# Another order of work inside a quarter of an attention pipeline: scores, projection, transposes, value products

## The diff under test

TensorE's order in a quarter becomes scores, projection, transposes, value products. ScalarE copies the projection out of `work` in the quarter in which it was made (`copy_qk` in 0 and 1, `copy_v` in 3) rather than in the next one, ahead of its exponentials; the copy of the transposes moves from ahead of both exponentials to between them; and the side work at a quarter's start now precedes the copy of the projection. The values get a second buffer. No instruction is added or removed.

```diff
--- before.py
+++ after.py
@@ -1218,7 +1218,7 @@
 
         qk32, qk_sw = al.sb("a1_qk32", [P, 2, 2, S]), al.sb("a1_qk_sw", [P, 2, S])
         qk_hi, qk_lo = al.sb("a1_qk_hi", [P, 2, 2, S], F16), al.sb("a1_qk_lo", [P, 2, 2, S], F16)
-        v32 = al.sb("a1_v32", [P, QT, 2 * HD])
+        v32 = al.sb("a1_v32", [P, 2, QT, 2 * HD])
         neg_max = al.sb("a1_neg_max", [P, QT, 2])
         sums = al.sb("a1_sums", [P, 2, 2, QT])
         rden, rden_T = al.sb("a1_rden", [P, 2, LANE]), al.sb("a1_rden_T", [P, 2, LANE])
@@ -1348,7 +1348,7 @@
                     wait(pe, att_done, u)
                 for h in range(2):
                     d = slice(h * HD, (h + 1) * HD)
-                    mm = pe.matmul(mixed[d, :], v32[:, c, d], pT[:, r, h, c, :], start=(c == 0), stop=(c == QT - 1))
+                    mm = pe.matmul(mixed[d, :], v32[:, r, c, d], pT[:, r, h, c, :], start=(c == 0), stop=(c == QT - 1))
                 mm.then_inc(mix_mm, 1)
 
 
@@ -1433,15 +1433,15 @@
                             scores(b, g, p + 1)
                     elif exists(*after):
                         scores(*after, 0)
-                    if exists(b, g):
-                        for h in range(2):
-                            turn(b, g, p, h)
                     if p < 2 and exists(*then):
                         project_qk(*then, p)
                     if p == 2 and exists(*older):
                         project_out(*older)
                     if p == 3 and exists(b, g):
                         project_v(b, g)
+                    if exists(b, g):
+                        for h in range(2):
+                            turn(b, g, p, h)
                     if exists(*last):
                         mix(*last, p)
                     slot_end(b, QT * g + p)
@@ -1464,21 +1464,20 @@
             def copy_v(b, g):
                 u = b * G + g
                 act.wait_ge(v_mm, u + 1)
-                wait(act, mix_mm, QT * u)
-                act.activation(v32[:, :, :], work[:, :].rearrange("p (i n) -> p i n", i=QT), ACT.Copy
+                wait(act, mix_mm, QT * (u - 1))
+                act.activation(v32[:, g % 2, :, :], work[:, :].rearrange("p (i n) -> p i n", i=QT), ACT.Copy
                                ).then_inc(v_done, 1)
 
-            def exps(b, g, p):
+            def exps(b, g, p, h):
                 u = b * G + g
                 n = QT * u + p
-                for h in range(2):
-                    act.wait_ge(max_done, 2 * n + h + 1)
-                    wait(act, turn_mm, 2 * n + h - 3)
-                    if p == 0 and h == 0:
-                        wait(act, rden_done, u - 1)
-                    act.activation(prob[:, p % 2, h, :], score[(2 * n + h) % 3][:, :], ACT.Exp,
-                                   bias=neg_max[:, p, h:h + 1], scale=-1.0, accum_out=sums[:, g % 2, h, p:p + 1]
-                                   ).then_inc(exp_done, 1)
+                act.wait_ge(max_done, 2 * n + h + 1)
+                wait(act, turn_mm, 2 * n + h - 3)
+                if p == 0 and h == 0:
+                    wait(act, rden_done, u - 1)
+                act.activation(prob[:, p % 2, h, :], score[(2 * n + h) % 3][:, :], ACT.Exp,
+                               bias=neg_max[:, p, h:h + 1], scale=-1.0, accum_out=sums[:, g % 2, h, p:p + 1]
+                               ).then_inc(exp_done, 1)
 
             def copy_p(b, g, p):
                 u = b * G + g
@@ -1564,19 +1563,20 @@
                     normalise(N3, b - 2, range(2 * ((t - 23) // 3), 2 * ((t - 23) // 3) + 2))
 
             def step(b, g):
-                after, then, last = shifted(b, g, 1), shifted(b, g, 2), shifted(b, g, -1)
+                after, then = shifted(b, g, 1), shifted(b, g, 2)
                 for p in range(QT):
-                    if p == 0 and exists(*last):
-                        copy_v(*last)
-                    if p in (1, 2) and exists(*then):
-                        copy_qk(*then, p - 1)
                     slot_start(b, QT * g + p)
+                    if p < 2 and exists(*then):
+                        copy_qk(*then, p)
+                    if p == QT - 1 and exists(b, g):
+                        copy_v(b, g)
+                    ahead = (b, g, p + 1) if p < QT - 1 else (*after, 0)
+                    if exists(*ahead[:2]):
+                        exps(*ahead, 0)
                     if exists(b, g):
                         copy_p(b, g, p)
-                        if p < QT - 1:
-                            exps(b, g, p + 1)
-                        elif exists(*after):
-                            exps(*after, 0)
+                    if exists(*ahead[:2]):
+                        exps(*ahead, 1)
                     if p < 2 and exists(*after):
                         rope_hi(*after, p)
                     slot_end(b, QT * g + p)
@@ -1588,7 +1588,8 @@
                     copy_qk(0, g, m)
             for m in range(2):
                 rope_hi(0, 0, m)
-            exps(0, 0, 0)
+            for h in range(2):
+                exps(0, 0, 0, h)
             all_units(step)
 
         @block.vector
```

## The computation

```python
def _L1_attn_ref(x, qkv_w, out_w, bias_p, bias_a, rope_freqs):
    qkv = (x @ qkv_w.T).reshape(Bb, Ss, 3, H, D)
    q, k, v = ...                      # (B, H, S, D)
    q = _rope(q, c, s)
    k = _rope(k, c, s)
    scores = jnp.einsum('bhqd,bhkd->bhqk', q, k) * SCALE
    dist = jnp.abs(pos[None, :] - pos[:, None])
    kb = -p * jnp.log1p(a * dist)
    attn = jax.nn.softmax(scores + kb[None], axis=-1)
    out = jnp.einsum('bhqk,bhkd->bhqd', attn, v)
    ...
    return out @ out_w.T
...
x = _layernorm(x + _L1_attn_ref(x, ...), axis=-1)
x = _layernorm(x + _L1_ffn_ref(x, L1_ffn_w_gate, L1_ffn_w_up, L1_ffn_w_down), axis=-1)
```

## Where the time went without the edit

| what | value |
|---|---|
| time, median of three runs | 3202.62 us (3201.51 to 3204.23) |
| the profiled execution | 3209.09 us, span 3207.4 us |
| busy share of the span | TensorE matmul 85%, VectorE 66%, GpSimd 63%, ScalarE 60% |
| chain that ended last | TensorE 59% of the span |
| the stage that the change touches | from about 1150 us to the end |

### One profiled run, no edit

The page is one execution under the profiler, slowest core; times in us unless marked ns, Lnnn a source line. Parts: engine busy times, 40 slices in busy tenths (PEclk is TensorE's granted clock), DMA queues, the critical chain, the costliest instruction groups (busy, mean ns, idle before and its releaser), DMA issues.

```text
span 3207.4 us, 63895 instructions
## 1 busy us (share of the span) xinstructions
PE 2719.6 (85%) x19037; PEld 1488.8 (46%) x19038; DVE 2112.3 (66%) x5348; ACT 1932.8 (60%) x4505; POOL 2022.3 (63%) x2001
## 2 busy tenths in 40 slices
PE   1999943008999389999999999999999999999994
PEld 1333322007888235555555555555555555555552
DVE  5799996003333556777777777777776777777762
ACT  1444412005666567777777777777777777777761
POOL 0011110774445488888888888888888888888742
PEclk8898965559999689999999999999999999999995
DMA  4000015111211222222222122222122222221210
GB/s 119 1 1 0 0 33 218 52 50 52 59 56 56 63 57 68 58 63 65 57 57 64 53 67 61 59 64 64 51 64 58 60 67 56 61 64 51 56 41 7
DMA packets 163894, 180.61 MB, mean 56 GB/s; under 512 B 38129, under 2 KB 101553, under 8 KB 162353
## 3 DMA queue, kind: packets, MB, share of 16 engines
q1 hardware_dynamic: 135856, 151.22, 16.6%
q0 software_dynamic: 8192, 16.79, 2.0%
q10 hardware_dynamic: 19584, 9.44, 1.0%
HBM read 74.04 MB, written 36.18 MB: 34 GB/s over the span
## 4 chain that ended last, share of the span: by engine, by line
PE 59%; POOL 3%; issue 1%; ACT 1%; DVE 1%; DMA 1%; SPq 0%; ACTq 0%; POOLq 0%; DVEq 0%
PE a_turned L1339 15%; PE a_mixed L1351 15%; PE a_score L1329 11%; PE a_work L1301 3%; PE a_work L93 2%; PE a_work L95 2%; PE a_work L94 2%; PE tl_side L1373 2%; PE tl_side L1404 1%; PE tl_side L1410 1%; PE tl_side L1366 1%; DMA a_qk_sw<-a_qk 1%; POOL a_qk_lo L1874 0%; POOL a_qk L1868 0%; POOL a_qk L1865 0%
## 5 line engine op out<-in xcount | busy, mean ns | idle before, releaser
L1602 DVE CUSTOM_DVE_ANT_0 a_score<-a_score,a_bias 128x512 f32<-128x512 f32 x1024 | 689.4, 715 | 322.5 <-PE a_score L1329 320.4
L1479 ACT ACTIVATE a_prob<-a_score,a_neg_max 128x512 f32<-128x512 f32 x1024 | 692.0, 685 | 26.8 <-DVE a_neg_max L1602 24.0
L1339 PE MATMUL a_turned<-ident,a_prob 128*128 128x128 f32 x4096 | 560.2, 280 | 0.0
L1488 ACT ACTIVATE a_pT<-a_turned 128x512 f32<-128x512 f32 x512 | 305.8, 597 | 420.4 <-PE a_turned L1339 418.1
L1351 PE MATMUL a_mixed<-a_pT,a_v 128*64 128x512 f32 x2048 | 551.9, 617 | 1.8 <-DVE a_attT L1628 1.6
L1339 PEld LDWEIGHTS a_turned<-ident,a_prob 128*128 128x128 f32 x4096 | 439.2, 141 | 217.5 <-issue 208.9
L1874 POOL TENSOR_TENSOR a_qk_lo<-a_qk,a_qk_hi 128x512 f16<-128x512 f32 x256 | 296.7, 1159 | 237.1 <-ACT a_qk_hi L1495 233.9
L1612 DVE COPY a_pT<-a_turned 128x512 f32<-128x512 f32 x512 | 351.4, 686 | 0.7 <-PE a_turned L1339 0.7
L1865 POOL TENSOR_TENSOR a_qk<-a_qk,a_cc 128x512 f32<-128x512 f32 x256 | 326.7, 1276 | 22.8 <-DMA a_qk_sw<-a_qk 22.3
L1868 POOL TENSOR_TENSOR a_qk<-a_qk,a_qk_sw 128x512 f32<-128x512 f32 x256 | 325.5, 1272 | 20.1
L1866 POOL TENSOR_TENSOR a_qk_sw<-a_qk_sw,a_ss 128x512 f32<-128x512 f32 x256 | 326.7, 1276 | 0.0
(11 more groups left out here) (308 smaller groups left out, 6266.5 us busy)
## 6 DMA issues: line engine op xcount, KB each, us to landing
a_qk_sw<-a_qk SPq DMA_DIRECT2D x1024, 64.0 KB
a_rden_bc<-a_rden_rows SPq DMA_DIRECT2D x256, 128.0 KB
moe_rows<-moe_zero SPq DMA_DIRECT2D x9, 1024.0 KB, 12.1
moe_in<-moe_rows SPq DMA_DIRECT2D x72, 128.0 KB, 2.1
moe_results<-moe_res ACTq DMA_DIRECT2D x72, 128.0 KB, 2.0
a_rden_rows<-a_rden_T SPq DMA_DIRECT2D x512, 1.0 KB
ld_stage<-in_xT_dram SPq DMA_DIRECT2D x16, 256.0 KB, 3.1
x_rows<-x_tok SPq DMA_DIRECT2D x16, 256.0 KB, 2.3
```

What stands on the lines that cost most here:

```text
L1339: mm = pe.transpose(turned[h][:, c, :], prob[:, p % 2, h, c * P:(c + 1) * P], ident[:, :])
L1479: act.activation(prob[:, p % 2, h, :], score[(2 * n + h) % 3][:, :], ACT.Exp, bias=neg_max[:, p, h:h + 1], scale=-1.0, accum_out=sums[:, g ...
L1488: act.activation(pT[:, g % 2, 0, :, p * P:(p + 1) * P], turned[0][:, :, :], ACT.Copy).then_inc(pT0_done, 1)
L1602: dve.tensor_tensor_reduce(out=bank[:, :], in0=bank[:, :], in1=bias[:, 2 * g + h, j:j + S], scale=-UNSCALE, scalar=BIG, op0=ALU.add, op1=A ...
```

## Timing with the edit

The edit hardly moved the run time (-0.16%).

| | before | after |
|---|---|---|
| median of 16 runs each | 3202.62 us | 3197.51 us (3195.53 to 3200.63) |
| ratio | | 0.9984, 95% interval 0.9976 to 0.9992 |
| profiled execution, its span | 3209.09, 3207.4 us | 3195.53, 3193.8 us |
| the stage, from the scores of its second quarter to its last scores | 1964.9 us | 1958.2 us |
| a middle batch, 32 quarters | 124.89 us | 124.52 us |

The kernel is 5.1 us faster, and the interval holds 2.6 to 7.7 us. The two spans differ by 13.6 us, but 7.2 us of that lie ahead of the stage (its first transposes start at 1118.8 and at 1111.6 us), where no instruction was changed, and the profiled execution of before was 6.5 us above its median. What belongs to the change is the 6.7 us of the table's fourth line, from the scores that open the stage's second quarter (at 1145.50 us before, 1138.21 after) to its last scores.

The account below looks back on a forecast made before the run. The prediction took TensorE to bound the last stage, so only seams and stalls could count: 3202.6 + 0 (seams) + about 3 (stalls, less small gains) = 3205 us, range 3189 to 3228.

Parts of the forecast that it names:

- What bounds the stage: Last stage: TensorE sets the pace, busy 1249.47 of 1250 us at clock 1.00; only seams and new stalls move the end.
- The seams add up to the same sum: Between TensorE's groups: two steps of about 0.09 us per quarter before and after, change 0, error 15 us either way.
- The strongest other side: TensorE's seams: projection hides the transposes' weight load, half-precision load shorter; 0.03 us saved per quarter, 3187 us; no separate chance.
- Stalls of about 3 to 5 us: ScalarE's copy or project_v's bank: 0 to 1 us in one or two quarters of 16 batches, about 5 us.
- ScalarE's new order and the early copies gain little by themselves: ScalarE: earlier exponential and early copy of the values gain little, since TensorE waits for neither; no size given.

## Afterwards

### Why the prediction was wrong: a seam was counted by its gap and not by the group behind it

The forecast was 3205 us, 2.4 us slower than before, in a range of 3189 to 3228; the kernel took 3197.51 us, 5.1 us less than before. The range held it, the direction was wrong.

**What bounds the stage: right.** TensorE was read as busy in all of the stage at its full granted clock, and it stayed so: 1247.9 of 1250 us after, 1249.5 before, at a granted clock of 1.00. The gain had to come from the seams between groups of matmuls or not at all.

**The seams add up to the same sum: wrong, and this is the step that failed.** The prediction put the change of the seams at nothing. It counted the gaps between groups: 0.09 us on leaving the scores, none between projection and transposes, 0.09 us ahead of the value products. All of that came out as counted, the same two steps before and after. What it left out is that the first matmul behind the scores is itself slower, and by how much depends on what it is. Spacing from the first matmul of a group to its second, from the starts in the traces (most common value; behind the scores the transposes' varies from 0.164 to 0.169):

| group | behind the scores | behind another full-width group | difference |
|---|---|---|---|
| transposes, full precision | 0.164 us | 0.109 us (0.115 behind the values' projection) | 0.055 |
| output projection, full precision | 0.214 us | 0.112 us | 0.102 |
| projection of queries or keys, half precision, 512 columns | 0.226 us | 0.216 us | 0.010 |
| projection of values, half precision, 128 columns | 0.066 us | 0.056 us | 0.010 |

Putting a half-precision projection behind the scores trades 0.055 for 0.010 us: 0.043 us less in the quarters with queries or keys and 0.038 in that with the values, 16 us in these 384 quarters (a quarter is the work on 128 queries of one pair of heads; the stage has 512). Putting the output projection there trades 0.055 for 0.102: 5.8 us more in 128 quarters. These changed first matmuls are the main cause of the measured gain: 16 us less, of which the output projection takes back 5.8 us and the waits below 3.9. It was shown from both sides. With the output projection alone put back behind the transposes, its quarter fell from 3.72 to 3.68 us and no other quarter of a middle batch moved. With the kernel before changed in nothing but the place of the values' projection, the quarter of that projection fell from 3.46 to 3.42 us and no other got shorter; three quarters of a batch got waits of 0.24 to 0.30 us, so that this kernel took 3213.27 us in a single execution, more than before.

The rows that the prediction quoted merge the eight transposes in one line "x8". It gives 0.93 us from their first start to the projection's, 116 ns each; that the first takes 164 and the others 109 is only seen in the start of each.

What the trace shows of the weight loads agrees with the order of these numbers. The weight load of the first transpose starts 0.01 us ahead of its matmul behind the scores, and 0.22 us ahead of it, during the last projection pass, behind the projection. The timeline of the loads, of the kernel before:

```profile
1158.13 0.86 PEld L1339 LDWEIGHTS a_turned<-ident,a_prob 128*128 128x128 f32 x8 [0.42 <-issue]
...
1159.81 0.20 PEld L1351 LDWEIGHTS a_mixed<-a_pT,a_v 128*64 128x64 f32 x4 [0.42 <-issue]
```

and of the changed kernel:

```profile
1161.18 1.01 PEld L1339 LDWEIGHTS a_turned<-ident,a_prob 128*128 128x128 f32 x8
```

The matmuls of these loads start at 1158.14, 1159.81 and 1161.40 us. The Trainium skill's page "TensorE: Matmul & The Clock Gate", section "Step-by-step: what each phase is for", says that TensorE pulls weight loads ahead of matmuls in flight where their row groups don't conflict or the load goes to the background buffer. The trace agrees for the transposes: behind the scores, which work in two halves of the rows, the load isn't ahead, and behind a full-width group it is. But halves of the rows aren't what it takes: the value products use all rows and half of the columns, and their load isn't ahead either behind a full-width projection (both at 1159.81). And a full-precision group of the feed-forward part that stands behind the value products has the same slow first matmul as behind the scores (0.165 us to the second, then 0.109). What goes with the missing lead in the trace is a change of the tile form, whichever way the tile is halved. The Trainium skill's page "TensorEngine Tiling (Array Packing)", section "Key Properties", says that a change of the tiling mode drains the engine. By that rule the number of changes counts (into the scores, out of them, into the value products), and the new order leaves it as it was; the two steps of 0.09 us that the trace shows on both sides agree. The load of a transpose lasts 0.14 us and that of the output projection 0.19 us, and the first spacing behind the scores (0.164, 0.214 us) is 0.03 us more each time, which fits a load that nothing hides. The half-precision load doesn't fit so simply: it lasts 0.10 us, and the values' first spacing there is 0.066. That the loads cause the 0.055 and 0.102 us is argued from these lines; no run changed a load alone.

**The strongest other side: right in kind.** The prediction named it as its rival: the projection might hide the load that enters the transposes and a half-precision load behind the scores might be shorter, 0.03 us in each quarter, 3187 us. The gain was 0.04 us in three quarters of a unit (one pair of heads), but the fourth, where full-precision weights come behind the scores, lost 0.045 us, and the waits took 3.9 us back. This, and not an equal sum, was the case to put in the middle.

**Stalls of about 3 to 5 us (the prediction estimates about 5 and adds about 3): right in size by luck, wrong in place.** They were expected in the quarters where ScalarE takes a magnitude for the feed-forward part, or behind the addition that frees the projections' bank. Neither shows a wait. The wait is 0.28 us in the first quarter of 14 batches, 3.9 us in all: the transposes come 0.65 us later, VectorE's copy of them starts 0.25 us later, and in one place of a batch VectorE has no gap behind it, with the feed-forward part's computation of scales (`scale_h`), the normalization and the maxima, to the exponential that frees the next scores' bank. It had ended 0.19 us ahead of them, of which 0.14 us passes in any case from its end to their start. With scale_h moved behind the next copy the quarter fell from 3.67 to 3.39 us and the kernel took 0.9969 of the time of before instead of 0.9984 (the two intervals overlap; the quarter doesn't leave it open).

The reason to expect ScalarE on the path was that its work in a quarter adds up to 3.6 us. That is a sum of lengths, and its instructions overlap in the trace of before:

```profile
2001.37 0.59 ACT L1462 ACTIVATE a_qk<-a_work 128x512 f32<-128x512 f32 x1
2001.84 0.60 ACT L1488 ACTIVATE a_pT<-a_turned 128x512 f32<-128x512 f32 x1
```

From start to start the same five pieces take 0.47 (copy of the projection), 0.49 (copy of the transposes), 0.66 and 0.66 (exponentials) and 0.52 us (half-precision copy): 2.8 us, so that ScalarE had 0.6 us of room in a quarter of 3.43 us.

**ScalarE's new order and the early copies gain little by themselves: right, but they are what the gain needs.** With TensorE's new order and ScalarE's old one (and the single buffer) the kernel took 3403.76 us in a single execution: the projections wait 0.9 to 1.0 us in two quarters of a unit for ScalarE to empty their bank, and 0.46 us in a third. With only ScalarE's copy of the transposes put back ahead of both exponentials it took 3212.57 us, again in one execution, since the exponential then ends so late that the next scores wait 0.03 to 0.07 us for it in most quarters without side work. The second buffer of the values was not tried by itself.

Without the two losses, the output projection's place and the late scale_h, the kernel took 3188.12 us, 0.9948 (0.9935 to 0.9962) of the time of before.

### What to carry to other kernels

Where an engine is busy without a gap, the order of its groups is still worth a look: read the start of each single instruction across a seam, since both the gap and a slower first instruction belong to its price, and multiply the difference by the number of seams. In this kernel it paid to put a group with half-precision weights behind the half-height tiles, and full-precision weights behind another full-width group. A move that is free on the bounding engine delays what others take from it: look over the whole period for the place where the receiving engine has no gap, because room of 0.4 us in most quarters says nothing of the one that has 0.05.

### What the runs showed of the hardware that was not expected

- The first matmul behind the half-height score tiles is slower by 0.055 us (full-precision transpose), 0.102 us (full-precision output projection) or 0.010 us (half precision), beside a step of 0.09 us that is the same for all three. Behind the half-width value products a full-precision transpose is slower by the same 0.055 us.
- Between full-width groups the change between half and full precision costs nothing: projection to transposes 0.22 us, which is the spacing of two projection passes. Only behind the short passes of the values' projection (0.056 us each) is the first transpose slower, by 0.006 us.
- All steady spacings were the same to 0.001 or 0.002 us in every kernel looked at here: 0.216 us for 512 half-precision columns, 0.056 for 128, 0.109 for a full-precision transpose. That made quarters comparable to 0.01 us across runs whose total times vary by 0.1 to 0.2%.
